# Transposing the q and k rows by DMA, and moving the next sequence's norm and q/k projection, in a two-layer attention and expert kernel

## The chip, the cores and the metric

The kernel runs on one core of one Trainium2 chip. The metric is the device time of one execution in microseconds (us). The core's engines are named as the profile names them: PE is TensorE (PEld its weight loads), DVE is VectorE, ACT is ScalarE, POOL is GpSimd, and SP is SyncE, which here only issues DMAs. A "q" behind an engine's name is its queue, in which DMAs are issued.

## The reference, cut to what matters

For each of 8 sequences of 512 tokens, 128 wide, the reference computes two layers:

```
x  = z
x  = x + attention1(layernorm(x))        # 16 heads of width 8, full softmax, bias after the output projection; it adds its own normed input
x  = x + ffn_block(layernorm(x))
ffn_block(x): h = rms(x);  q, k = rms per head;  causal attention;  first 32 output columns zeroed
              xf = rms(x); router: softmax over 4 experts, the best 2 kept, renormed; four expert networks; first 32 columns zeroed
```

The head width is only 8, so the score products have a short inner dimension, and both attentions need softmax over 512 keys for 16 heads of each sequence.

## The kernel before, in words

**Splitting into rows.** A score must be exact to float32, but the products are done in bfloat16. So each q and k value is split into three bfloat16 parts. `q_tok` and `k_tok` hold, for each token (partition) and head, 64 columns (`ROWS`): six 8-wide groups of parts, whose products sum to the full product, and two columns at `MAX_ROW` that carry minus the row maximum on q's side and ones on k's. Two heads make a pair of 128 columns. Transposed, the pair fills the 128 partitions of `q_t` (rows by tokens) and of `k_t`. `k_t` has an extra dimension of 2: its half 0 has the even head's 64 rows with zeros below, and half 1 has the odd head's 64 rows with zeros above, so that one 128-deep matmul with the pair's `q_t` gives one head's scores. The zeros of `k_t` are written once at the start, on POOL (L541).

**Steps of one attention.** A "score" task (PE L1051, with a causal mask product L1054 in layer 1) computes one tile of 128 queries by up to 512 keys of one head, and DVE takes its negative maximum (`neg_max`, L821). There are 64 tiles (16 heads by 4 blocks) in each layer of each sequence. After 16 tiles (4 heads), a "max_rows" task puts the maxima into `q_t`: PE transposes `q_tok` again (L1065), and ACT copies the result (L662). A "shifted" task (L1078, L1081) computes the transposed scores, already less the maximum, of two heads into a `wide` PSUM buffer, and ACT writes their exponentials to `probs` (L672). A "values" task multiplies them with v (L1093). An attention has 16 steps of two shifted tasks and one values task.

**The "rows" tasks.** Ahead of an attention, four tasks `("rows", layer, what, half)` transpose the tokens' rows. In each, PE makes 16 transposes of 128x128 into a `wide` buffer (L1035). For q, DVE copies the buffer to `q_t` (L809). For k, ACT copies its upper 64 partitions to `k_t` half 0 (L656) and DVE its lower 64 to half 1 (L811). The rows come from "part1" and "part2" (DVE L789, L791, L796, L799, L800), which split q and k, and from "parts_in_rows", in which ACT fills `q_tok` (L647 to L649) and POOL fills `k_tok` (L590 to L592).

**The order of the work.** The order is written out by hand and is the same on all engines, since every engine walks the same list of tasks and does its own part of each. In a steady period, the first half is the layer-1 attention of one sequence (numbered "attention 2" in the tables), and the second half is the layer-0 attention of the next. The score tiles of a half run ahead: layer 0's first 22 tiles are in the first half and layer 1's first 30 in the second. The strings `TILES2` and `TILES1` say how many tiles each step holds. The tables `BESIDE2` (first half) and `BESIDE1` (second half) name the other tasks and the half-step, 0 to 31, behind which each stands. `BESIDE2` holds, as "preparation 1", the next sequence's layer 0: two layernorms ("stats" and "apply", w 0 and 1), the transpose of the result ("norm_t", PE L959, ACT L621), the projection ("qk", PE L1008, ACT L630; "v", L1018), the parts and the rows. `BESIDE1` holds "preparation 2" (layer 1's parts and rows) and the experts, down to the four "down" tasks (PE L1144, DVE L922). Where a half has no attention of its own (at the start and the end), `alone` puts two tiles ahead of each task from a given task on: the tiles may start once `("rows", following, "k", 1)` has been done.

**Waits.** `wide` has two buffers, which the qk, v, rows, shifted and expert tasks share in turn; `score` has two as well. A stats task leaves its variance to POOL, which makes 1/sqrt of it (`rstd`, L568), and "apply" waits for that. SP issues the load of each sequence (L501) once POOL has written `res1`, and each store (L473) once its last down task is through, in a loop of its own.

## Time and profile before

| | us |
|---|---|
| median of 3 runs (1505.44 to 1510.46) | 1506.11 |
| the profiled execution, its own time | 1507.75 |
| span of that profile | 1506.0 |
| PE busy (8370 matmuls) | 1203.4 (80%) |
| DVE busy | 1002.2 (67%) |
| ACT busy | 788.4 (52%) |
| POOL busy | 189.2 (13%) |

The span is the time from the first to the last instruction that the profiler saw, 1.75 us less than the profiled execution's own time. Busy shares are averages over the whole span; the PE's matmuls overlap, so a busy PE is not one at its peak. A row such as "A L1 <- B L2" in a list of waits says how long engine A stood idle in front of its line L1 until B's line L2 released it. Rows of the timeline give the start, the duration, the engine, the line and the operation, "xN" for N of them in a row, and in brackets the idle time before and what ended it. Once the pipeline is filled, the program repeats with a period of 174.00 us, six times over.

### The profile page before, as it was taken

How to read it: one execution, taken by the hardware profiler on the slowest of the kernel's cores; microseconds unless marked ns; L12 is line 12 of the kernel's file. 1: busy time of each engine (PE TensorE's matmuls, PEld its weight loads, DVE VectorE, ACT ScalarE, POOL GpSimd, SP SyncE). 2: the span in 40 equal slices, each digit the busy share in tenths (PEclk: the TensorE clock that was granted, in tenths of full speed). 3: DMA queues.
4: the chain of work that ended last, by engine and by line, in shares of the span. 5: the costliest groups of instructions: out<-in, count | busy, mean ns of one | idle time of the engine just before them, and what ended most of it. 6: DMA issues, size and time to landing. Idle time of an engine off the chain costs nothing.

```text
span 1506.0 us, 22039 instructions
## 1 busy us (share of the span) xinstructions
PE 1203.4 (80%) x8370; PEld 604.0 (40%) x8370; DVE 1002.2 (67%) x2361; ACT 788.4 (52%) x916; POOL 189.2 (13%) x239
## 2 busy tenths in 40 slices
PE   1696589878887888878887888878888788877877
PEld 1333234423444334523354334534345234444544
DVE  1675887786487846796477865877477964654522
ACT  1264275646555574646646564546746475453342
POOL 8103010210020100301012100301002100110000
PEclk8698799989999899999999899999999999988788
DMA  2000000000000000000000000000000000000000
GB/s 68 8 1 8 0 1 1 8 1 0 1 8 8 1 1 8 8 1 1 1 8 8 1 1 7 3 6 1 1 8 1 1 0 1 8 1 1 8 1 7
DMA packets 12630, 7.90 MB, mean 5 GB/s; under 512 B 1129, under 2 KB 12526, under 8 KB 12526
## 3 DMA queue, kind: packets, MB, share of 16 engines
q1 hardware_dynamic: 12526, 6.50, 1.5%
q8 instruction: 68, 1.11, 0.3%
q14 instruction: 36, 0.29, 0.1%
HBM read 4.40 MB, written 2.10 MB: 4 GB/s over the span
## 4 chain that ended last, share of the span: by engine, by line
PE 42%; DVE 29%; issue 12%; ACT 9%; DVEq 4%; POOL 3%; POOLq 0%; DMA 0%; ACTq 0%
DVE neg_max L821 13%; PE score L1051 8%; PE wide L1132 8%; PE pv L1093 7%; PE wide L1078 5%; PE score L1144 4%; DVEq L720 4%; ACT probs L672 4%; DVE n L750 2%; PE turn L959 2%; PE wide L1035 2%; ACT L672 2%; DVE x L922 1%; ACT k_t L656 1%; PE score L1054 1%
## 5 line engine op out<-in xcount | busy, mean ns | idle before, releaser
L821 DVE TENSOR_REDUCE neg_max<-score 128x1 f32<-128x512 f32 (+3 forms) x1024 | 561.0, 585 | 217.7 <-PE score L1054 146.9
L672 ACT ACTIVATE probs<-wide 128x1024 f32<-128x1024 f32 (+3 forms) x512 | 429.0, 863 | 338.8 <-PE wide L1078 200.9
L1051 PE MATMUL score<-k_t,q_t 128*128 128x512 bf16 (+3 forms) x1024 | 363.0, 371 | 155.4 <-DVE neg_max L821 119.0
L1078 PE MATMUL wide<-q_t,k_t 128*128 128x512 bf16 (+3 forms) x1024 | 279.9, 346 | 13.7 <-DVE q_t L809 4.8
L1051 PEld LDWEIGHTS score<-k_t,q_t 128*128 128x128 bf16 x1024 | 99.5, 99 | 476.0 <-DVE neg_max L821 350.6
L1093 PE MATMUL pv<-probs,v_one 128*32 128x512 f32 (+3 forms) x2048 | 237.2, 536 | 1.0 <-ACT probs L672 0.8
L1078 PEld LDWEIGHTS wide<-q_t,k_t 128*128 128x128 bf16 x1024 | 95.9, 100 | 94.7 <-ACT probs L672 25.4
L662 ACT ACTIVATE q_t<-turn 128x1024 bf16<-128x1024 bf16 x64 | 65.4, 1021 | 90.9 <-PE turn L1065 90.4
L1054 PE MATMUL score<-mask_qk,id_b 128*128 128x128 bf16 x512 | 111.8, 224 | 0.0
L1081 PE MATMUL wide<-mask_kq,id_b 128*128 128x128 bf16 x512 | 103.2, 223 | 0.0
L1132 PE MATMUL wide<-att_t,wt 128*128 128x512 f32 x144 | 73.7, 651 | 12.1 <-ACT k_t L656 7.3
L552 POOL TENSOR_TENSOR ms<-mv,eps 128x4 f32<-128x4 f32 x24 | 4.8, 199 | 619.6 <-DVE mv L738 619.6
L694 ACT ACTIVATE room<-wide 128x1024 f32<-128x1024 f32 x48 | 49.1, 1023 | 55.2 <-PE wide L1132 55.0
L922 DVE SCALAR_TENSOR_TENSOR x<-score,wts,x 128x96 f32<-128x96 f32 x128 | 40.7, 318 | 54.6 <-PE score L1144 46.2
L1144 PE MATMUL score<-wt,room 128*128 128x96 f32 x512 | 65.7, 290 | 3.9 <-DVE neg_max L821 2.1
L1093 PEld LDWEIGHTS pv<-probs,v_one 128*32 128x32 f32 x2048 | 41.0, 109 | 68.7 <-issue 58.4
L1132 PE MATMUL wide<-room,wt 128*128 128x512 f32 x128 | 58.3, 598 | 10.6 <-ACT probs L672 8.7
L1144 PEld LDWEIGHTS score<-wt,room 128*128 128x128 f32 x512 | 63.7, 205 | 7.1 <-issue 4.6
L656 ACT ACTIVATE k_t<-wide 64x2048 bf16<-64x2048 bf16 x32 | 59.6, 1868 | 10.9 <-PE wide L1035 10.9
L590 POOL TENSOR_TENSOR k_tok<-rest,part 128x512 bf16<-128x512 f32 x16 | 18.4, 1153 | 367.9 <-DVE part L796 367.9
L811 DVE COPY k_t<-wide 64x2048 bf16<-64x2048 bf16 x32 | 39.2, 1227 | 27.9 <-PE wide L1035 27.7
L678 ACT ACTIVATE o_t<-pv 128x512 f32<-128x512 f32 x64 | 38.4, 600 | 34.2 <-PE pv L1093 34.2
(156 smaller groups left out, 1415.8 us busy)
## 6 DMA issues: line engine op xcount, KB each, us to landing
x<-in_L_attn_z_dram SPq DMA_DIRECT2D x8, 256.0 KB, 2.9
out_dram<-x SPq DMA_DIRECT2D x8, 256.0 KB, 2.3
room<-in_L_ffn_e_l_dram SPq DMA_DIRECT2D x2, 256.0 KB
room<-in_L_ffn_e_up_dram SPq DMA_DIRECT2D x2, 128.0 KB
room<-in_L_ffn_e_w_dram SPq DMA_DIRECT2D x2, 128.0 KB
room<-in_L_ffn_e_l_dram SPq DMA_DIRECT2D x2, 128.0 KB
room<-in_L_ffn_e_down_dram SPq DMA_DIRECT2D x2, 128.0 KB
room<-in_L_attn_w_qkv_dram SPq DMA_DIRECT2D x1, 192.0 KB
```

The lines of the kernel that those rows point to most:

```text
L656: nc.scalar.activation(flat(k_t[layer][0:ROWS, 0, 4 * half:4 * half + 4, :]), flat(wide[buf][0:ROWS, :, :]).bitcast(BF16), ACT.Copy).then_ ...
L662: nc.scalar.activation(flat(q_t[layer][:, 2 * g:2 * g + 2, :]), turn[:, :].bitcast(BF16), ACT.Copy).then_inc(turn_free, 1)
L672: nc.scalar.activation(probs[:, i % RING, 2 * half:2 * half + 2, c0:], wide[buf][:, :, c0:], ACT.Exp).then_inc(wide_free[buf], 1)
L720: dve.drain()
L821: nc.vector.tensor_reduce(neg_max[:, layer, qb, h:h + 1], score[buf][:, 0:width], AX.X, ALU.max, negate=True).then_inc(score_free, 1)
L1051: ins = nc.tensor.matmul(score[buf][:, 0:width], q_t[layer][:, h // 2, P * qb:P * (qb + 1)], k_t[layer][:, h % 2, h // 2, 0:width], start= ...
L1054: ins = nc.tensor.matmul(score[buf][:, P * qb:width], id_b[:, :], mask_qk[:, :], start=False, stop=True)
L1078: ins = nc.tensor.matmul(wide[buf][:, k, c0:], k_t[layer][:, k, pair, P * kb:P * (kb + 1)], q_t[layer][:, pair, c0:], start=True, stop=not ...
L1081: ins = nc.tensor.matmul(wide[buf][:, k, c0:c0 + P], id_b[:, :], mask_kq[:, :], start=False, stop=True)
L1093: ins = nc.tensor.matmul(pv[32 * j:32 * j + 32, c0:], v_one[layer][:, kb, GROUP * g + j, :], probs[:, i % RING, j, c0:], start=(kb == 0), ...
L1132: ins = nc.tensor.matmul(wide[buf][:, a, :], wt[:, at + len(srcs) * a + k, :], moving, start=(k == 0), stop=(k == len(srcs) - 1))
L1144: ins = nc.tensor.matmul(score[buf][:, OUTC * e:OUTC * (e + 1)], hid[source][:, a, P * k:P * (k + 1)], wt[:, at + a, KEPT:], start=(a == 0 ...
```

## The change: transposes by DMA, and a new order at the seam of two periods

The four rows tasks of a layer become one task on SP, with 12 DMA transposes of 128 tokens by 1024 columns each (256 KB): 4 for the even heads' half of `k_t`, 4 for `q_t`, 4 for the odd heads' half. They write all 128 partitions, so `k_tok` is twice as large and holds the zeros itself, which are written once; the memsets of `k_t` are gone. The score tiles of a group of four heads are taken in the order 0, 2, 1, 3 (`head_block`), so that the first 8 tiles need only the even half. PE, DVE and ACT have no rows task any more. POOL writes `k_tok` in six instructions in place of three. New waits: PE at tile 0 for 8 DMAs and at tile 8 for the other 4; POOL, ACT and DVE for the previous transposes out of the buffers that they refill.

The next sequence's stats, apply, norm_t and qk of layer 0 stand in a new part, "next preparation 1", at half-steps 24 to 31 of the second half, beside the down tasks, which are spread a little. Part1, part2, parts_in_rows and rows of layer 0 follow at half-steps 0 and 1 of the first half. In `alone`, the tiles of layer 0 may start after `("norm_t", 1)` and those of layer 1 after `("expert", 3)`. SP walks the same list now. The counting of semaphores (`Slot`, `Now`) is rewritten for an order that isn't periodic at its seams, which issues nothing.

```diff
 BESIDE2 = (
-    (1, "preparation 1", "stats", 0),
-    (3, "preparation 1", "apply", 0),
-    (3, "preparation 1", "stats", 1),
+    (0, "preparation 1", "part1", 0),
+    (1, "preparation 1", "part2", 0),
+    (1, "preparation 1", "parts_in_rows", 0),
+    (1, "preparation 1", "rows", 0),
     (5, "attention 2", "keep_y"),
     (5, "end of attention 1", "group_out", 0, 3),
-    (6, "preparation 1", "apply", 1),
     (7, "end of attention 1", "att_t", 0),
-    (8, "preparation 1", "norm_t", 0),
+    (7, "preparation 1", "v", 0),
...
     (5, "preparation 2", "parts_in_rows", 1),
+    (5, "preparation 2", "rows", 1),
...
+    (24, "next preparation 1", "stats", 0),
     (25, "experts", "down", 0),
-    (29, "experts", "down", 1),
+    (26, "next preparation 1", "apply", 0),
+    (27, "next preparation 1", "stats", 1),
+    (28, "experts", "down", 1),
+    (29, "next preparation 1", "apply", 1),
     (29, "experts", "down", 2),
-    (29, "experts", "down", 3),
+    (30, "next preparation 1", "norm_t", 0),
+    (30, "experts", "down", 3),
+    (31, "next preparation 1", "qk", 0),
...
+def head_block(tile):
+
+    h, qb = divmod(tile, BLOCKS)
+    return GROUP * (h // GROUP) + (0, 2, 1, 3)[h % GROUP], qb
...
-        k_tok = sb("k_tok", [P, BLOCKS, HEADS, ROWS], BF16)
+        k_tok = sb("k_tok", [P, 2, BLOCKS, PAIRS, 2, ROWS], BF16)
...
+                elif name == "rows":
+
+                    layer = args[0]
+                    if not now.first_seq():
+                        sp.wait_ge(wide_full, now.fill("wide", ("shifted", layer, STEPS - 1, 1)) + 1)
+
+                    def k_half(a):
+                        for k in range(BLOCKS):
+                            sp.dma_start_transpose(out=k_t[layer][:, a, :, P * k:P * (k + 1)],
+                                                   in_=k_tok[:, a, k, :, :, :].rearrange("p h b r -> p (h b r)")).then_inc(kt_landed[layer], 16)
+
+                    sp.wait_ge(consts, 2)
+                    sp.wait_ge(ktok_ready[layer], now.seq(1, 1))
+                    k_half(0)
+                    sp.wait_ge(qtok_ready[layer], now.seq(1, 1))
+                    sp.wait_ge(q3_ready[layer], now.seq(1, 1))
+                    for k in range(BLOCKS):
+                        sp.dma_start_transpose(out=q_t[layer][:, :, P * k:P * (k + 1)],
+                                               in_=q_tok[layer][:, k, :, :].rearrange("p h r -> p (h r)")).then_inc(qt_landed[layer], 16)
+                    k_half(1)
...
-                nc.gpsimd.memset(k_t[i][:, :, :, :], 0.0)
                 nc.gpsimd.memset(v_one[i][:, :, :, :], 0.0)
-            link(nc.gpsimd.memset(k_tok[:, :, :, :], 0.0))
+            link(nc.gpsimd.memset(k_tok[:, :, :, :, :, :].rearrange("p a t h b r -> p (a t h b r)"), 0.0))
             for i in range(2):
                 nc.gpsimd.memset(v_one[i][:, :, :, HD:HD + 1], 1.0)
-            nc.gpsimd.memset(k_tok[:, :, :, MAX_ROW:MAX_ROW + 2], 1.0).then_inc(consts, 1)
+                last = nc.gpsimd.memset(k_tok[:, i, :, :, i, MAX_ROW:MAX_ROW + 2].rearrange("p t h r -> p (t h) r"), 1.0)
+            last.then_inc(consts, 1)
...
+                    if not now.first_seq():
+                        pool.wait_ge(kt_landed[layer], now.seq(32 * BLOCKS))
+                    if layer or not now.first_seq():
+                        pool.wait_ge(kt_landed[1 - layer], now.past(("rows", 1 - layer), 32 * BLOCKS))
+                    G = BLOCKS * PAIRS
+                    for a in range(2):
+                        k_rows = k_tok[:, a, :, :, a, 0:MAX_ROW].rearrange("p t h (s d) -> p (t h) s d", d=HD)
+                        p1, p2, r = (m[:, 1, :, :].rearrange("p t (h b d) -> p (t h) b d", b=2, d=HD)[:, :, a, :] for m in (part1, part2, rest))
+                        nc.gpsimd.tensor_tensor(k_rows[:, :, 5, :], r, p2, ALU.subtract)
+                        nc.gpsimd.tensor_copy(k_rows[:, :, 0:5:2, :], p1.unsqueeze(2).broadcast_to([P, G, 3, HD]))
+                        last = nc.gpsimd.tensor_copy(k_rows[:, :, 1:4:2, :], p2.unsqueeze(2).broadcast_to([P, G, 2, HD]))
+                    last.then_inc(ktok_ready[layer], 1)
...
+                        act.wait_ge(qt_landed[layer], now.seq(16 * BLOCKS))
...
-                elif name == "rows":
-
-                    layer, what, half = args
-                    if what == "k":
-                        buf, full, _, _ = wide_of(now)
-                        act.wait_ge(wide_full, full)
-                        nc.scalar.activation(flat(k_t[layer][0:ROWS, 0, 4 * half:4 * half + 4, :]),
-                                             flat(wide[buf][0:ROWS, :, :]).bitcast(BF16), ACT.Copy).then_inc(k_even[layer], 1)
...
+                            dve.wait_ge(res1_ready, now.seq(1))
...
+                        dve.wait_ge(qt_landed[layer], now.seq(16 * BLOCKS))
...
-                    dve.wait_ge(wide_full, full)
-                    if what == "q":
-                        ins = nc.vector.tensor_copy(flat(q_t[layer][:, 4 * half:4 * half + 4, :]), flat(wide[buf][:, :, :]).bitcast(BF16))
-                    else:
-                        ins = nc.vector.tensor_copy(flat(k_t[layer][ROWS:, 1, 4 * half:4 * half + 4, :]),
-                                                    flat(wide[buf][ROWS:, :, :]).bitcast(BF16))
-                    ins.then_inc(wide_free[buf], 1)
...
-                    buf = wide_wait(now)
-                    dst = flat(wide[buf][:, :, :]).bitcast(BF16)
-                    for a in range(4):
-                        pair = 4 * half + a
-                        for k in range(BLOCKS):
-                            ins = nc.tensor.transpose(dst[:, TOKENS * a + P * k:TOKENS * a + P * (k + 1)],
-                                                      src[:, k, 2 * pair:2 * pair + 2, :].rearrange("p h r -> p (h r)"), id_b[:, :])
-                    ins.then_inc(wide_full, 1)
-                    if what == "k":
-                        shared[buf] = (k_even[layer], now.seq(2, half + 1))
...
-                        written(now, ("rows", layer, "k", 1), ("rows", layer, "q", 1))
-                        pe.wait_ge(k_even[layer], now.seq(2, 2))
+                        pe.wait_ge(kt_landed[layer], now.seq(32 * BLOCKS, 16 * BLOCKS))
+                        pe.wait_ge(qt_landed[layer], now.seq(16 * BLOCKS, 16 * BLOCKS))
+                    elif tile == 2 * BLOCKS:
+
+                        pe.wait_ge(kt_landed[layer], now.seq(32 * BLOCKS, 32 * BLOCKS))
...```

Three places show the new order. The first is DVE in the first half of a steady period, from the last tiles ahead of half-step 1 on. Here `bn`, `mv`, `z` and `n` are the next sequence's two norms, `part` and `rest` are part1 and part2. Before:

```order
L821 TENSOR_REDUCE neg_max<-score 128x1 x5
L735 BN_STATS bn<-x 128x6 x4
L738 BN_AGGR mv<-bn 128x2 x4
L821 TENSOR_REDUCE neg_max<-score 128x1 x4
L747 TENSOR_SCALAR z<-x,mv,rstd 128x128 x4
L735 BN_STATS bn<-z 128x6 x4
L738 BN_AGGR mv<-bn 128x2 x4
L821 TENSOR_REDUCE neg_max<-score 128x1 x4
L837 RECIPROCAL rec<-turn 128x16
L839 TENSOR_TENSOR att<-turn,rec 128x4x32
```

And of the change:

```order
L819 TENSOR_REDUCE neg_max<-score 128x1 x2
L796 CAST part<-qk 128x1024
L798 TENSOR_TENSOR rest<-qk,part 128x1024
L819 TENSOR_REDUCE neg_max<-score 128x1 x3
L803 CAST part<-rest 128x1024
L808 MEMSET q_tok 128x64
L809 TENSOR_TENSOR q_tok<-rest,part 128x64x8
L819 TENSOR_REDUCE neg_max<-score 128x1 x8
L835 RECIPROCAL rec<-turn 128x16
L837 TENSOR_TENSOR att<-turn,rec 128x4x32
```

The norms have left this place, and the parts, which stood some 25 rows further on, have taken it.

The second place is PE in the middle of the first half, steps 7 to 9, where the rows tasks stood. Before:

```order
L1035 MATMUL wide<-id_b,q_tok 128x128 x16
L1093 MATMUL pv<-probs,v_one 32x256 x4
L1051 MATMUL score<-k_t,q_t 128x384
L1054 MATMUL score<-mask_qk,id_b 128x128
L1078 MATMUL wide<-q_t,k_t 128x512
L1081 MATMUL wide<-mask_kq,id_b 128x128
L1078 MATMUL wide<-q_t,k_t 128x512
L1081 MATMUL wide<-mask_kq,id_b 128x128
L1078 MATMUL wide<-q_t,k_t 128x512
L1081 MATMUL wide<-mask_kq,id_b 128x128
L1078 MATMUL wide<-q_t,k_t 128x512
L1081 MATMUL wide<-mask_kq,id_b 128x128
```

And of the change (the lines have other numbers there: 1070 is values, 1028 score, 1055 shifted):

```order
L1070 MATMUL pv<-probs,v_one 32x256 x4
L1028 MATMUL score<-k_t,q_t 128x384
L1031 MATMUL score<-mask_qk,id_b 128x128
L1055 MATMUL wide<-q_t,k_t 128x512
L1058 MATMUL wide<-mask_kq,id_b 128x128
L1055 MATMUL wide<-q_t,k_t 128x512
L1058 MATMUL wide<-mask_kq,id_b 128x128
L1055 MATMUL wide<-q_t,k_t 128x512
L1058 MATMUL wide<-mask_kq,id_b 128x128
L1055 MATMUL wide<-q_t,k_t 128x512
L1058 MATMUL wide<-mask_kq,id_b 128x128
```

Only the 16 transposes ahead of the values task have gone; the tiles and the shifted tasks stand as they did.

The third place is PE at the end of the second half, which before held the last three down tasks as one block of 24 matmuls (L1144, x24). Of the change, from the last down task on (1120 is down, 956 a transpose to `turn`, 1001 the q/k projection, 1042 max_rows):

```order
L1028 MATMUL score<-k_t,q_t 128x512
L1031 MATMUL score<-mask_qk,id_b 128x128
L1055 MATMUL wide<-q_t,k_t 128x512 x2
L956 MATMUL turn<-id_f,n 128x128 x4
L1120 MATMUL score<-wt,room 128x96 x8
L1028 MATMUL score<-k_t,q_t 128x128
L1031 MATMUL score<-mask_qk,id_b 128x128
L1028 MATMUL score<-k_t,q_t 128x256
L1031 MATMUL score<-mask_qk,id_b 128x128
L1042 MATMUL turn<-id_b,q_tok 128x128 x8
L1055 MATMUL wide<-q_t,k_t 128x512 x2
L1001 MATMUL wide<-wqkv,n_t 128x256 x4
```

The norm's transpose and the projection now stand between the last shifted tasks of the second half, and the down tasks are one by one.

## Rows read from the trace of the kernel before

**Rows 1.** Busy time by stretch: the first half of a period, and the whole.

```profile
core 0: us, PE busy (x) PEld busy (x) DVE busy (x) ACT busy (x) POOL busy (x), PEclk, DMA share, GB/s
598.60:668.00 69.40, 55.45 (x474) 30.72 (x472) 57.17 (x131) 35.52 (x49) 12.81 (x18) 0.93 0.02 5
...
598.60:772.60 174.00, 145.43 (x1044) 72.41 (x1042) 124.39 (x295) 99.40 (x116) 19.71 (x26) 0.96 0.01 4
```

**Rows 2.** The list of waits, its longest wait of PE.

```profile
PEld score L1051 <- DVE neg_max L821: 350.6, 488, 4.2
```

**Rows 3.** Groups by line, whole span: the instructions of the rows tasks.

```profile
L656 ACT ACTIVATE k_t<-wide 64x2048 bf16<-64x2048 bf16 x32 | 59.6, 1868 | 10.9 <-PE wide L1035 10.9
L1035 PE MATMUL wide<-id_b,q_tok 128*128 128x128 bf16 x512 | 40.6, 245 | 14.7 <-ACT q_tok L649 14.0 <-ACT probs L672 0.6
L811 DVE COPY k_t<-wide 64x2048 bf16<-64x2048 bf16 x32 | 39.2, 1227 | 27.9 <-PE wide L1035 27.7
L809 DVE COPY q_t<-wide 128x2048 bf16<-128x2048 bf16 x32 | 38.7, 1212 | 12.2 <-PE wide L1035 12.2
L1035 PE MATMUL wide<-id_b,k_tok 128*128 128x128 bf16 x512 | 34.7, 222 | 4.7 <-ACT probs L672 3.4 <-DVE q_t L809 1.1
```

**Rows 4.** The chain that ended last: its rows pieces in one first half.

```profile
628.46 1.14 DVE q_t L809
...
630.37 0.93 PE wide L1035 x16
...
634.37 1.83 ACT k_t L656
...
637.28 0.89 PE wide L1035 x16
```

**Rows 5.** DVE's timeline: one instruction group, with POOL busy and with POOL idle.

```profile
624.30 3.83 DVE L750 TENSOR_SCALAR n<-y_new,rstd 128x128 f32<-128x128 f32 x4
...
697.53 0.86 DVE L750 TENSOR_SCALAR n<-y,rstd 128x128 f32<-128x128 f32 x4
```

**Rows 6.** Timelines of DVE and PE: two pieces of the work that moves.

```profile
600.19 1.11 DVE L747 TENSOR_SCALAR z<-x,mv,rstd 128x128 f32<-128x128 f32 x4
...
612.95 1.89 PE L1008 MATMUL wide<-wqkv,n_t 128*128 128x256 f32 x8
```

**Rows 7.** Timelines of PE and POOL: landmarks of one period.

```profile
594.80 0.38 PE L1078 MATMUL wide<-q_t,k_t 128*128 128x512 bf16 x1
...
625.58 1.04 POOL L592 COPY k_tok<-part 128x1024 bf16<-128x1024 bf16 x1
...
639.79 0.38 PE L1051 MATMUL score<-k_t,q_t 128*128 128x512 bf16 x1
...
680.14 1.03 POOL L592 COPY k_tok<-part 128x1024 bf16<-128x1024 bf16 x1
...
731.79 0.22 PE L1051 MATMUL score<-k_t,q_t 128*128 128x128 bf16 x1
```

**Rows 8.** The list of DMA issues: KB each, median us from issue to landing.

```profile
x<-in_L_attn_z_dram SPq DMA_DIRECT2D x8, 256.0 KB, 2.9
```

**Rows 9.** SP queue's timeline: the issue of such a load.

```profile
12.64 0.43 SPq L497 DMA_DIRECT2D x<-in_L_attn_z_dram  x1
```

**Rows 10.** Groups by line: POOL's memsets of `k_t`.

```profile
L541 POOL MEMSET k_t<- 128x8192 bf16 x2 | 13.9, 6929 | 0.0
```

**Rows 11.** The timeline of the start, up to the first score tile.

```profile
33.24 1.11 DVE L747 TENSOR_SCALAR z<-x,mv,rstd 128x128 f32<-128x128 f32 x4 [8.24 <-POOL rstd L568]
...
50.91 1.03 POOL L592 COPY k_tok<-part 128x1024 bf16<-128x1024 bf16 x1
...
58.64 0.59 PE L1051 MATMUL score<-k_t,q_t 128*128 128x512 bf16 x2 [2.20 <-DVE k_t L811]
```

**Rows 12.** PE's timeline: the hole between the first attention and the next tiles.

```profile
123.40 1.06 PE L1093 MATMUL pv<-probs,v_one 128*32 128x512 f32 x8 [0.75 <-ACT probs L672]
...
153.00 1.01 PE L1051 MATMUL score<-k_t,q_t 128*128 128x512 bf16 x2 [2.64 <-issue]
```

201 lines of the change are left out of this document (79 added, 122 removed).

## The prediction

> **What bounds the kernel now.** I read the busy times by stretch first, for one steady period of 174 us, of which there are six. PE is busy for 145.4 us of it and DVE for 124.4; in the first half DVE (57.2 of 69.4 us) is ahead of PE (55.5), and in the second, by difference, PE (90.0 of 104.6) is well ahead of DVE (67.2) [rows 1]. Then the list of waits: PE's longest by far is for DVE's maxima, 350.6 us over the run [rows 2]. So two in-order engines with two score buffers between them hold each other up. PE's work counts everywhere, DVE's mostly in the first half. The groups by line give the price of the rows tasks: 75.3 us of PE, 77.9 of DVE and 59.6 of ACT, for 16 layers of sequences [rows 3]. Last the chain that ended last: in one first half it runs through four rows pieces, 4.8 us in all [rows 4], and through three like them (3.9 us) in the second half. So the rows lie on the path, and 8.7 us by the chain stands beside 9.4 by PE's busy time (75.3/8).
>
> **The rows leave three engines.** PE is in order and meets the transposes with work queued behind them. I take its whole 9.4 us per period as gained. DVE's 9.7 and ACT's 7.4 go as well (77.9/8, 59.6/8); part of that is the idle time of PE behind the copies, about 2.5 us a period. Since tiles keep their places, other waits will fill some of it: I take 1.0 us. Ends: 8.7 and 12.
>
> **The norms and the projection move over the seam.** Out of the first half go on DVE two groups of BN_STATS and BN_AGGR and two of applying, of 1.1 us each [rows 6] and by estimate as much for the statistics, so some 4.8 us; on PE the projection's 1.9 us [rows 6] and the norm's transpose, 0.6. The first half is DVE's, so I take 4.5 us off it. The same instructions land in the second half, where PE rules: 2.5 us of PE in full, and 1.5 to 2.3 of DVE's 4.8, since DVE has 37 us to spare there but PE waits for a tile whenever DVE is held in front of it. That is 4.0 back, and a gain of 0.5. Ends: a loss of 3 (no gain in the first half beyond PE's 2.5, all 4.8 of DVE's on the path behind), a gain of 2 (the spread down tasks leave no hole).
>
> **Part1 and part2 come earlier**, into steps 0 and 1, which hold 7 and 4 tiles. DVE is held there by 4 us that stood among fewer tiles; PE waits 1 to 2 us more, and I charge 1.4. ACT's `q_tok` copies wait behind part2 there, with the exponentials queued behind them, as they did before.
>
> **POOL and DVE no longer meet.** The four instructions of L750 take 3.83 us while POOL fills `k_tok` and writes `res1`, and 0.86 at a place where POOL is idle [rows 5]. POOL's fill now comes ten half-steps earlier; `res1` (two adds) still follows the statistics directly. I take 1.5 of the 3.0 us. Ends: 0 and 3. POOL's six instructions for three move the same elements; nothing but the DMAs waits for them, and a rstd behind them is ten half-steps away.
>
> Sum for a steady period: 9.4 + 1.0 + 0.5 - 1.4 + 1.5 = **11 us**, so 66 for the six.
>
> **The DMAs.** Tile 0 waits for 8 transposes, tile 8 for 4 more. In the period shown, the first half starts at 594.8 and layer 0's tile 0 runs at 639.8, 45 us later; a first half shorter by about 9 leaves 36. The parts now begin with the half. By DVE's and POOL's durations `k_tok` is full some 12 us in, as against 625.6 + 1.0 - 594.8 = 31.8 before [rows 7]. So 24 us are left. For layer 1, `k_tok` is full at 681.2 and tile 0 runs at 731.8 [rows 7], less 4.7 of rows: 46 us are left. No row shows a transposing DMA. The nearest is the load of `x`, of the same 256 KB, 2.9 us from issue to landing [rows 8], and 0.43 us of issue [rows 9]. If they overlap like loads, eight take 7 x 0.43 + 2.9 = 5.9 us; one after the other, 23.2, which just fits into 24. Twice the load's price is the far end, since a transpose writes in pieces. I take 2 us each, between the row's two readings: 16 us for eight, hidden in both layers. If that cover goes, each us per DMA above 3.0 costs 8 us for each sequence of layer 0. SP has nothing else to issue between but a load and a store that are wanted tens of us later.
>
> The Trainium skill (VectorE: DVE Perf Modes, "The three transpose paths") speaks against this change: it prices a 128x128 bf16 transpose by DMA at 1309 ns beside TensorE's 390 and advises TensorE. By it, as an estimate, one of these DMAs of eight such blocks would take 10.5 us, eight of them 84; that is 60 and 38 us too long in the two layers, and the time would be about 2180 us. Its page Advanced Engine Details and Errata ("X-Bar Transpose (TRN2)") says instead that such DMAs are as fast as regular ones. No row here can decide between the two.
>
> **Start and ends.** DVE waits 8.24 us for the first rstd, which stands behind POOL's memsets. Two of `k_t` go, 13.9 us [rows 10], and the one of `k_tok` doubles to the size of one of them (3.5 more), so POOL is free some 10 us earlier, and all but about 1.3 of that wait goes: -7. From a full `k_tok` to tile 0 it took 58.6 - 51.9 = 6.7 us [rows 11]; now 8 x 2 and the landing, 18: +11. In the hole between 124.5 and 153.0 [rows 12], the next sequence's norms, projection and rows stood beside the previous one's. Now the parts start at once, the DMAs land near 146, and the norm chain ends before: -7, with +2 for the same tasks at the first second half. Layer 1's rows there: -4.7. The last of the full periods has no next sequence, so nothing comes back in its second half: -4. In the last experts the rows go too, but six tiles fewer stand between tasks: -3. Together about -12.7.
>
> The profiled execution took 1507.75, 1.6 above the median of the runs. Its span is 1506.0; less 66 and 12.7 it is 1427.3, and with the 1.75 around it, less the 1.6 to the median, about **1428 us**.
>
> **The rivals.**
> *A. DVE and ACT keep the pace.* The rows were partly covered. Only what the chain shows of them goes (8.7), the parts cost 2, and the moved tasks cost 2.5 more than they return: some 4.5 us a period. For it: PE's waits for maxima [rows 2]. Against it: DVE loses more than PE does. Time 1506 - 27 - 8 = **1471**.
> *B. The transposing DMAs are slow.* The new wait at tile 0 takes the place of the rows tasks. At twice the load's price, 5.8 us, eight take 46: 22 us too long in layer 0, nothing in layer 1. Seven sequences wait so (154), and the start costs 8 x 3.8 = 30 more: 1428 + 184 = **1612**. The break-even is where 7 x (8c - 24) + 8 x (c - 2) = 78, at c = 4.1 us each. For it: no row shows such a DMA, and it rearranges every element; the first page named is this rival, at a higher price still. Against it: the load's 2.9 holds the whole way from HBM.
> *C. It comes out even*: gains as in A with a stall of some 5 us a period, within 0.3% of **1506** (0.3%, 4.5 us, is about what a measurement of this kernel can tell from no change).
>
> PE's granted clock is 0.96 in the period and 0.93 in its first half [rows 1]. A PE that idles more in the first half could lose a few hundredths more of it, up to 3 us a period; this is in the range, not in the sum.
>
> **How the numbers follow.** The forecast has 0.66, A 0.12, B 0.16, C 0.04; 0.02 is left for a gain between C and A. Faster by over 0.3% is 0.66 + 0.12 + 0.02 = 0.80, same 0.04, slower 0.16. With the better ends, a period gains 15 to 16 us and the sides 18: 1396. With the worse, it gains 4 to 5, which is A, and the clock takes 1 more: 1476. From 1394 to 1478 leaves out B and C, 0.2 in all.
>
> **What would show it.** The period should be near 163 us, and no wait of PE for k_t or q_t transposes at tile 0 in steady periods; one would be B. The time from a first transpose's issue to the landing of the eighth should be below 24 us. The first half should shrink by 9 to 10 us, the second by 1 to 2, and L752 (L750 before) should come below 3 us. A second half that grows, or a first that shrinks by less than 6, is A. At the start the first rstd should come some 7 us earlier, and tile 0 some 4 later. A DMA above 4.1 us, or a period above 174, would make the forecast wrong.

## The result, and the profile after

The changed kernel takes **1496.96 us**, the median of 5 runs (1495.85 to 1500.06); beside it the kernel before took 1508.8. The ratio is 0.9929, 95% interval 0.9908 to 0.9949: faster, but by 0.7% where 5.2% had been forecast. The profiled execution took 1500.06 us. Of the kernels below, one execution of `e3` took 3517 us, in a slow state, and is left out of its numbers.

The span and the busy times from the page of the profile, and PE's granted clock in 40 slices of the span, in tenths:

```profile
span 1498.3 us, 20159 instructions
PE 1160.1 (77%) x7346; PEld 546.3 (36%) x7346; DVE 918.7 (61%) x2297; ACT 731.4 (49%) x884; POOL 186.0 (12%) x286
PEclk8598699999898999989899999989999899978788
```

DVE and ACT lost 83.5 and 57.0 us, about what the rows tasks held [rows 3]. PE lost 43.3, where they had held 75.3. And the steady period is what it was: the output stores of three successive sequences are issued at 762.92, 936.21 and 1110.69, in the mean 173.9 us apart.

Busy time by stretch, of the kernel before and then of the changed one. The cut is PE's first block of transposed scores of each attention (L1055, before L1078). Each pair has the first half and then the second half of the same period; the columns are those of [rows 1].

```profile
594.80:667.90 73.10, 58.93 (x502) 32.12 (x499) 60.46 (x146) 37.78 (x51) 12.81 (x18) 0.93 0.02 5
667.90:768.80 100.90, 86.50 (x545) 40.29 (x544) 63.92 (x150) 61.61 (x64) 6.90 (x8) 0.98 0.01 3
```

```profile
592.70:660.40 67.70, 52.92 (x424) 25.95 (x423) 51.15 (x117) 32.34 (x47) 10.98 (x17) 0.92 0.30 51
660.40:767.60 107.20, 88.77 (x493) 40.56 (x492) 62.99 (x170) 60.08 (x64) 9.70 (x15) 0.94 0.18 33
```

The first half shrank by 5.4 us and PE's busy time in it by 6.0; that DVE lost 9.3 there bought nothing more, and DVE's idle time grew by 3.9. The second half grew by 6.3: PE is busy for 2.3 us longer although it lost more work than it got, and its clock went from 0.98 to 0.94. By step, the second half is shorter up to step 11 (3.2 us in sum, mean of five), and its last four steps grew from 27.1 to 36.3 us. Of these 9.2 us about 5.0 are PE's busy time (the moved tasks, and 6.8 us more at the low clock) and 4.5 its waits: 2.3 more for DVE's `x` and 1.9 more for its maxima (means of the five periods, from the traces).

What stands there. First PE's timeline of the kernel before, then of the changed one: the down tasks (L1144, now L1120) and the waits behind them.

```profile
744.33 2.00 PE L1144 MATMUL score<-wt,room 128*128 128x96 f32 x16 [0.36 <-DVE neg_max L821]
...
748.00 0.23 PE L1051 MATMUL score<-k_t,q_t 128*128 128x128 bf16 x1 [1.41 <-DVE x L922]
...
755.85 5.53 PE L1144 MATMUL score<-wt,room 128*128 128x96 f32 x48
...
762.97 0.28 PE L1051 MATMUL score<-k_t,q_t 128*128 128x256 bf16 x1 [1.47 <-DVE x L922]
```

```profile
733.73 0.28 PE L1028 MATMUL score<-k_t,q_t 128*128 128x256 bf16 x1 [1.27 <-DVE neg_max L819]
...
734.68 2.99 PE L1120 MATMUL score<-wt,room 128*128 128x96 f32 x16 [0.36 <-ACT probs L673]
...
739.52 0.29 PE L1028 MATMUL score<-k_t,q_t 128*128 128x128 bf16 x1 [1.32 <-DVE x L920]
...
749.06 1.92 PE L1120 MATMUL score<-wt,room 128*128 128x96 f32 x16
...
752.57 0.39 PE L1028 MATMUL score<-k_t,q_t 128*128 128x512 bf16 x1 [0.94 <-DVE x L920]
...
756.81 0.28 PE L1028 MATMUL score<-k_t,q_t 128*128 128x256 bf16 x1 [1.48 <-DVE x L920]
...
762.96 0.28 PE L1028 MATMUL score<-k_t,q_t 128*128 128x256 bf16 x1 [1.48 <-DVE x L920]
```

Two things are to be seen. Spread out, the down tasks have four waits for DVE's `x` in place of two (5.2 us for 2.9). And the first down task takes 2.99 us where a later one takes 1.92: PE's granted clock is 0.50 there, 1.2 GHz, just behind waits of 1.27 and 0.36 us. The row of that stretch, and that of the last four steps of the kernel before, all at 2.4 GHz (a granted clock of 1.00):

```profile
735.50:745.70 10.20, 8.62 (x38) 4.01 (x38) 5.35 (x17) 2.19 (x3) 0.00 (x0) 0.50 0.00 1
```

```profile
742.00:768.80 26.80, 22.69 (x178) 13.21 (x177) 17.96 (x48) 10.73 (x11) 0.00 (x0) 1.00 0.04 11
```

The list of waits, answering [rows 2], with the wait for `x`, in the kernel before and then in the changed one:

```profile
PE score L1051 <- DVE x L922: 22.6, 16, 1.6
```

```profile
PEld score L1028 <- DVE neg_max L819: 348.8, 470, 3.4
...
PE score L1028 <- DVE x L920: 37.1, 28, 1.6
```

**The DMAs** were a little cheaper than taken: 13 us for eight, where 16 had been forecast. The list of issues (it gives no size for them, and 3.4 is the median of us to landing), SP's timeline, POOL's last fill of `k_tok`, and PE's tile 0 of layer 0:

```profile
k_t<-k_tok SPq DMA_TRANSPOSE x128, 3.4
...
q_t<-q_tok SPq DMA_TRANSPOSE x64, 3.4
```

```profile
601.29 0.61 POOL L598 COPY k_tok<-part 128x512 bf16<-128x512 bf16 x1
...
601.99 5.48 SPq L490 DMA_TRANSPOSE k_t<-k_tok  x4
607.56 5.41 SPq L499 DMA_TRANSPOSE q_t<-q_tok  x4
...
632.10 0.39 PE L1028 MATMUL score<-k_t,q_t 128*128 128x512 bf16 x1
```

Four are issued in 5.4 us, so 1.36 us apart, and the eighth has landed 13 us after the first was issued, 17 us ahead of tile 0, which waits for nothing. The Trainium skill (VectorE: DVE Perf Modes, "The three transpose paths") has 1309 ns for a 128x128 block by DMA. Here eight such blocks land in 3.4 us, and DMAs of eight follow each other in 1.36, 0.17 us a block. For this use its page Advanced Engine Details and Errata ("X-Bar Transpose (TRN2)"), as fast as regular DMAs, is much the nearer one: the load of `x` lands in 3.0.

The start, answering [rows 11]:

```profile
26.04 1.11 DVE L749 TENSOR_SCALAR z<-x,mv,rstd 128x128 f32<-128x128 f32 x4 [1.56 <-POOL rstd L570]
...
44.86 0.61 POOL L598 COPY k_tok<-part 128x512 bf16<-128x512 bf16 x1
...
48.12 0.38 SPq L481 DMA_DIRECT2D x<-in_L_attn_z_dram  x1
48.62 5.47 SPq L490 DMA_TRANSPOSE k_t<-k_tok  x4
...
61.69 1.01 PE L1028 MATMUL score<-k_t,q_t 128*128 128x512 bf16 x2 [22.86 <-issue]
```

The first rstd comes 7.2 us earlier, and tile 0 3.1 later. Of the 16.2 us between a full `k_tok` and tile 0, 3.1 are SP's: in its order the load of the next `x`, which waits for `res1`, stands ahead of the transposes.

### The profile page after: what moved, and what is told of

It reads as the page before. It is cut to its first block, busy times and chain, and to the rows that moved or that the text cites. A ratio compares the mean times of both kernels' runs of the same rounds, so it can differ in the third digit from the quotient of the medians.

```text
span 1498.3 us, 20159 instructions
## 1 busy us (share of the span) xinstructions
PE 1160.1 (77%) x7346; PEld 546.3 (36%) x7346; DVE 918.7 (61%) x2297; ACT 731.4 (49%) x884; POOL 186.0 (12%) x286
## 4 chain that ended last, share of the span: by engine, by line
issue 42%; PE 24%; DVE 17%; POOL 6%; ACT 5%; DVEq 3%; SPq 1%; POOLq 1%; DMA 1%; ACTq 0%
DVE neg_max L819 8%; PE score L1028 6%; PE pv L1070 4%; PE wide L1108 3%; PE wide L1055 3%; DVEq L720 3%; ACT probs L673 3%; POOL rstd L570 2%; PE score L1120 2%; PE turn L956 1%; POOL k_tok L597 1%; PE wide L1001 1%; DVE x L920 1%; PE turn L1042 1%; DVE rest L798 1%
## 5 line engine op out<-in xcount | busy, mean ns | idle before, releaser
L819 DVE TENSOR_REDUCE neg_max<-score 128x1 f32<-128x512 f32 (+3 forms) x1024 | 562.4, 585 | 283.1 <-PE score L1031 177.7
L673 ACT ACTIVATE probs<-wide 128x1024 f32<-128x1024 f32 (+3 forms) x512 | 427.5, 865 | 339.0 <-PE wide L1055 196.3
L1028 PE MATMUL score<-k_t,q_t 128*128 128x512 bf16 (+3 forms) x1024 | 370.6, 379 | 195.5 <-DVE neg_max L819 127.7
L1028 PEld LDWEIGHTS score<-k_t,q_t 128*128 128x128 bf16 x1024 | 102.2, 101 | 527.8 <-DVE neg_max L819 348.8
L1055 PE MATMUL wide<-q_t,k_t 128*128 128x512 bf16 (+3 forms) x1024 | 280.7, 348 | 8.7 <-ACT probs L673 6.7
L1070 PE MATMUL pv<-probs,v_one 128*32 128x512 f32 (+3 forms) x2048 | 243.7, 549 | 0.2
L1055 PEld LDWEIGHTS wide<-q_t,k_t 128*128 128x128 bf16 x1024 | 96.7, 100 | 89.5 <-ACT probs L673 32.0
L1031 PE MATMUL score<-mask_qk,id_b 128*128 128x128 bf16 x512 | 113.9, 228 | 0.0
L1058 PE MATMUL wide<-mask_kq,id_b 128*128 128x128 bf16 x512 | 103.7, 223 | 0.0
L920 DVE SCALAR_TENSOR_TENSOR x<-score,wts,x 128x96 f32<-128x96 f32 x128 | 40.7, 318 | 69.6 <-PE score L1120 61.5
L596 POOL TENSOR_TENSOR k_tok<-rest,part 128x256 bf16<-128x256 f32 x32 | 21.2, 664 | 494.9 <-DVE part L803 494.9
L1120 PE MATMUL score<-wt,room 128*128 128x96 f32 x512 | 68.6, 293 | 4.1 <-ACT room L694 1.9
L1120 PEld LDWEIGHTS score<-wt,room 128*128 128x128 f32 x512 | 65.7, 207 | 8.9 <-ACT probs L673 3.0
L554 POOL TENSOR_TENSOR ms<-mv,eps 128x4 f32<-128x4 f32 x24 | 4.8, 199 | 506.4 <-DVE mv L740 506.4
L1070 PEld LDWEIGHTS pv<-probs,v_one 128*32 128x32 f32 x2048 | 41.5, 110 | 69.9 <-issue 61.2
L1031 PEld LDWEIGHTS score<-mask_qk,id_b 128*128 128x128 bf16 x512 | 52.0, 102 | 10.0 <-issue 6.7
L956 PE MATMUL turn<-id_f,n 128*128 128x128 f32 x96 | 18.8, 330 | 44.7 <-DVE n L752 35.1
## 6 DMA issues: line engine op xcount, KB each, us to landing
x<-in_L_attn_z_dram SPq DMA_DIRECT2D x8, 256.0 KB, 3.0
out_dram<-x SPq DMA_DIRECT2D x8, 256.0 KB, 2.3
room<-in_L_ffn_e_l_dram SPq DMA_DIRECT2D x2, 256.0 KB
```

The source lines that it names most:

```text
L673: nc.scalar.activation(probs[:, i % RING, 2 * half:2 * half + 2, c0:], wide[buf][:, :, c0:], ACT.Exp).then_inc(wide_free[buf], 1)
L819: nc.vector.tensor_reduce(neg_max[:, layer, qb, h:h + 1], score[buf][:, 0:width], AX.X, ALU.max, negate=True).then_inc(score_free, 1)
L920: ins = nc.vector.scalar_tensor_tensor(out=x1[:, k, KEPT:], in0=score[buf][:, OUTC * e:OUTC * (e + 1)], scalar=wts[:, k, e:e + 1], in1=x1[ ...
L1028: ins = nc.tensor.matmul(score[buf][:, 0:width], q_t[layer][:, h // 2, P * qb:P * (qb + 1)], k_t[layer][:, h % 2, h // 2, 0:width], start= ...
L1031: ins = nc.tensor.matmul(score[buf][:, P * qb:width], id_b[:, :], mask_qk[:, :], start=False, stop=True)
L1055: ins = nc.tensor.matmul(wide[buf][:, k, c0:], k_t[layer][:, k, pair, P * kb:P * (kb + 1)], q_t[layer][:, pair, c0:], start=True, stop=not ...
```

## The experiments

All kernels are edits of the changed one, except where "before" is said; the text calls them `e1` and so on. In the table "total" is the median time in us, and the ratio is to the kernel before, run beside it. The other columns are worked out from the traces: means over five steady periods, cut at ACT's first exponential of each half. "1st" and "2nd" are the two halves, and "low" is the time per period at 1.2 GHz. PE's busy time stands where the trace holds all matmuls; in the others about 110 are missing.

```
kernel                     total  ratio (95%)              period  1st    2nd    low   PE busy
before                     1506   1                        174.3   73.4  100.9  13.6  145.5
changed                    1497   0.9929 (0.9908-0.9949)   174.2   67.2  106.9  20.5  140.7
e4_dma_only                1500   0.9929 (0.9905-0.9953)   171.6   73.4   98.2  21.2
e5_move_only               1557   1.0312 (1.0295-1.0330)   181.8   72.3  109.5  17.8
e1_downs_together          1491   0.9880 (0.9865-0.9895)   173.7   68.2  105.5  21.9
e2_norm_early              1483   0.9823 (0.9808-0.9837)   171.0   68.6  102.4  17.8
e3_early_and_together      1460   0.9705 (0.9665-0.9745)   167.4   67.9   99.5  15.0  138.2
e8_six_more_dmas           1532   1.0177 (1.0150-1.0203)   175.1   67.6  107.4  23.2  142.0
e7_parts_later             1493   0.9908 (0.9882-0.9934)   171.8   69.7  102.1  16.4  139.0
e6_tiles_into_rows_place   1454   0.9655 (0.9625-0.9685)   167.0   64.6  102.4  13.7  137.1
e9_early_together_tiles    1444   0.9576 (0.9540-0.9613)   164.7   64.2  100.5  12.3
e10_lighter_start          1447   0.9605 (0.9572-0.9638)   166.1   65.7  100.4  15.0
e12_res1_later             1447   0.9602 (0.9569-0.9635)   166.2   65.2  101.0  17.0
e11_second_half_tiles      1427   0.9477 (0.9440-0.9515)   163.5   64.6   98.9  10.2
e15_second_half_flat       1431   0.9466 (0.9396-0.9536)   163.7   64.5   99.2  16.4
e14_tables_only            1439   0.9549 (0.9510-0.9589)   164.6   63.6  101.0   5.4
e13_res1_after_norm        1412   0.9368 (0.9330-0.9405)   160.6   62.5   98.1   4.7
e16_before_new_table       1507   0.9985 (0.9960-1.0010)   174.0   74.9   99.1  16.4  146.5
e17_dma_best_without_move  1474   0.9779 (0.9732-0.9827)   168.5   73.9   94.6  17.1  138.6
```

The last columns give a way to split a period. In the six complete traces with DMAs, PE's busy time less half of the low time is 130.0 to 130.8 us; in the two with rows on PE, 138.7 and 138.3. So at one clock the rows are worth about 8 us of PE's busy time a period, a us at 1.2 GHz costs half a us of it, and what is left of the period are PE's waits. Before: 138.7 + 6.8 of clock + 28.8 of waits. Changed: 130.4 + 10.3 + 33.5. **The rows gave 8.3, the clock took 3.5 of it back, and new waits 4.7.**

That is a split of PE's time, and the whole feels less of the clock than PE does. The kernel before ran 41 times beside these experiments, with spans from 1497.0 us at a granted clock of 0.937 to 1512.5 at 0.922: 47 us more at 1.2 GHz for 15.5 us. A line through all 41 gives 0.29 us of span for each us at the low clock, and `e9` and `e12` below, the same order in the steady periods, give 0.32. So of the 6.9 us more at 1.2 GHz, some 2 are lost to the period, as an estimate, and the waits that the new order made take the other 6. The last four steps of the second half hold most of them. In what follows the clock is priced at 0.29.

**The two halves of the change, apart.** `e4_dma_only` puts norm, projection and parts back into the first half (parts at half-steps 11 and 12, the DMAs behind them) and the down tasks back to back:

```diff
-    (0, "preparation 1", "part1", 0),
+    (1, "preparation 1", "stats", 0),
...
+    (11, "preparation 1", "part1", 0),
...
+    (12, "preparation 1", "rows", 0),
...
-    (24, "next preparation 1", "stats", 0),
```

> The DMA half of the change alone: rows by DMA, but norm, projection and parts of the next sequence back at their old places in the first half (parts at half-steps 11 and 12, the DMAs after them), down tasks as before. Theory 1: the rows are worth what PE lost less the clock, 3.2 us in the second half and about as much in the first; but k_tok is then full only some 30 us into the first half, the DMAs land 14 us later, and tile 0 waits 2 to 4 us for them. Period about 171, whole about 1482 us. The recorded forecast (rows worth 10.4 us a period, and no wait) would give a period of 163.6 and 1433 us. A third case: tile 0 waits so long (over 6 us) that the period is 174 or more, 1506 us.

The period is 171.6, as expected. PE's tile 0 waits for the DMAs (its timeline, behind POOL's last fill at 627.25; it waits for 2.3 to 3.3 us in the steady periods):

```profile
627.25 0.61 POOL L598 COPY k_tok<-part 128x512 bf16<-128x512 bf16 x1
...
640.92 0.50 PE L1028 MATMUL score<-k_t,q_t 128*128 128x512 bf16 x1 [2.89 <-issue]
```

The 2.7 us gained, 2.9 of this wait and 2.2 for 7.6 us more at the low clock make 7.8, near the 8.3 that the rows held. The whole came to 1500 us and not to the expected 1482: the start, the hole behind the first attention and the last layer-1 attention of a full period took 4.0, 6.4 and 3.3 us more than before.

`e5_move_only` keeps the rows on PE, DVE and ACT at their old places, in the changed order, spread down tasks and early parts included:

```diff
+    (15, "preparation 1", "rows", 0, "q", 0),
...
-    (5, "preparation 2", "rows", 1),
+    (11, "preparation 2", "rows", 1, "q", 0),
```

> The other half alone: rows transposed on PE and copied by DVE and ACT as before, at their old places, but norm and projection of the next sequence beside the down tasks and the parts at the start of the first half, as in the changed kernel. Theory 1: the second half grows by its end (+9.2 us, a little less if the clock holds), the early parts cost 2.3, and the first half gets back PE's 2.5 and part of DVE's 4.8, some 5: period about 180, whole about 1545 us. The recorded forecast (the move gives 0.5 and the missing overlap 1.5, the parts cost 1.4) would give a period of 173.4 and 1502 us.

181.8: the new order by itself costs 7.6 us a period and 3.1% in all, where the forecast's terms gave a small gain. The first half gave 1.1 back and the second took 8.6. With the DMAs there it costs 2.6 (171.6 to 174.2). Of the 5.0 between these two prices, 2.9 is the wait at tile 0, which the move takes away.

**What crowds the end of the second half.** `e1_downs_together`:

```diff
-    (28, "experts", "down", 1),
...
+    (29, "experts", "down", 1),
     (29, "experts", "down", 2),
+    (29, "experts", "down", 3),
...
-    (30, "experts", "down", 3),
```

> The changed kernel, with the last three down tasks back to back again (beside half-step 29), as before the change. Both traces cut at PE's first block of probabilities of each half give: first half 73.1 -> 67.2 us, second half 100.9 -> 107.1, and all of the growth stands in its last eight half-steps (27.1 -> 36.3). Theory 1: of these 9.2 us 2.5 are the moved PE work, some 2.5 are stalls, since each down task is now followed by its own wait for DVE's x (1.3 to 1.5 us, four in all instead of two), and some 3.3 are a stretch of 10.2 us at half the clock that was not there before. Then the last eight half-steps come to 34 us or less, the period from 174 to about 171.5, the whole to 1480 us, and less if the half clock goes as well. Rival: the norm's DVE work holds PE up wherever the down tasks stand; then the period stays within 0.5 us of 174 and the whole within 4 us of 1497.

Only 0.5: for the period this is the rival's value, though the whole fell by 6 us, more than its 4. The two added stalls for `x` did go: `e1`'s list of waits has 21.1 us in 15 waits of PE's L1028 for `x`, where the changed kernel has 37.1 in 28, and in the last four steps they fell from 5.2 to 2.8 us. But these steps got only 1.4 us shorter, as PE now waits 1.05 us for ACT's `n_t` in front of the max_rows transposes and 0.4 longer for maxima, and the first half grew by 1.0 with 2.7 us more of it at the low clock. `e2_norm_early`:

```diff
+    (17, "next preparation 1", "stats", 0),
+    (18, "next preparation 1", "apply", 0),
...
+    (19, "next preparation 1", "stats", 1),
...
+    (21, "next preparation 1", "apply", 1),
...
-    (24, "next preparation 1", "stats", 0),
+    (24, "next preparation 1", "norm_t", 0),
...
+    (25, "next preparation 1", "qk", 0),
...
```

> The changed kernel, with the next sequence's statistics and norm beside half-steps 17 to 21 of the second half, its transpose at 24 and its projection at 25, instead of 24 to 31. DVE is busy for 11.1 of the 26.8 us from half-step 19 to 24. Theory 1: DVE's part of the moved work costs PE waits only because it stands among the tiles and down tasks at the end; among the experts it is hidden. The last eight half-steps come to some 32 us instead of 36.3, half-steps 19 to 24 grow by at most 1, the period to about 170.5, the whole to about 1474. Rival: what is moved costs the same wherever it stands in the second half (PE's own time and its clock); then the period stays within 1 us of 174 and the whole near 1497.

3.2 us less a period, with steps 6 to 9, beside the experts, 2.2 longer in sum and the last four 6.2 shorter. So the norm's place is worth something. Both together:

> Both of the edits of the first two experiments: norm beside half-steps 17 to 25 of the second half, down tasks back to back. Alone they took 3.2 and 0.5 us from the period. If the down tasks' stalls are worth 2 us, as counted in the trace, and the first edit only failed to show it because the low clock stayed, the period comes to 168 to 170.5 and the whole to 1465 to 1479 us; if the spread down tasks cost nothing, the period is 170.5 to 171.5 and the whole 1478 to 1485.

167.4: together 6.8 us where they had 3.7 apart, the second half back from 106.9 to 99.5, and its time at the low clock from 10.9 to 4.1. The two edits are worth more together than the sum of each alone: with the norm gone from these steps nothing took the place of the stalls for `x`, and PE's waits in the last four steps fell to 2.8 us, from 8.5 in the changed kernel.

**The DMAs put off, to test the cover.** `e8_six_more_dmas` issues six more of the same DMAs ahead of the q ones, into a tile that nothing reads.

```diff
+                    for _ in range(2):
+                        for k in range(3):
+                            sp.dma_start_transpose(out=twice[:, k, :, :], in_=k_tok[:, 0, k, :, :, :]...)
+                        sp.wait_ge(twice_landed, 48 * count[0])
```

> The changed kernel with six more transposing DMAs in each layer of each sequence, between the first four and the q ones: the same source, into a tile that nothing reads, three and three, each three waited for by the queue. They put off the landing of the first eight by some 13 us (six times 1.36 us of issue and two waits of 2 to 3). In the changed kernel's period shown the eight have landed some 21 us before tile 0 of layer 0. Theory 1: the DMAs lie off the path in steady periods, and contention of their packets costs nothing: period 174.2 plus at most 0.3, start and first halves +13 once or twice, whole 1497 to 1525 us. Rival: the DMAs are what took the gain (they hold up engines or each other, 30% of the DMA time in the first half): then six more on twelve cost a period 3 us or more, whole above 1530.

The period grew by 0.9, of which the clock would be 0.8 (2.7 us more of it low), so the DMAs cost nothing there that can be told from noise. The whole grew by 35 us, more than I expected, by the start (12), the first and second layer-0 attention (10 and 5) and the layer-1 attention of the seventh sequence (3): where nothing covers them they count in full. (The cover is 17 us; the 21 of the expectation was misread.)

**The tables of tiles.** `e6` changes one string of `e2`, and `e7` moves its parts to half-steps 4 and 5. `e9`, `e10`, `e11` and `e15` start from `e3`, `e14` from the changed kernel, `e16` from the kernel before, `e17` from `e4`.

```diff
-TILES2 = '7444 6223 1002 4063'
+TILES2 = '6444 4222 4444 2033'      (e6, e9, e11 to e15)
+TILES2 = '4445 4323 4444 2033'      (e10)
-TILES1 = '6246 2343 3363 8768'
+TILES1 = '6246 3454 4454 5556'      (e11, e13, e14, e16, e17)
+TILES1 = '6246 4555 5554 4444'      (e15)
```

> The kernel with the early norm, with the first half's table of tiles per step changed from 7444 6223 1002 4063 to 6444 4222 4444 2033: steps 8 to 11 held almost none, since the rows tasks stood there; DVE is busy for 5.9 of their 11.4 us, but for 12.8 of 13.1 in steps 4 to 7 and 23.6 of 25.7 in steps 12 to 15. Theory 1: the gain of DVE's share of the rows was lost because the table left its hole empty. The first half falls by 2 to 4 us, the period to 167 to 169, the whole to 1452 to 1470. Rival: PE is full in steps 8 to 11 and pays for each tile there what DVE gets back: period within 1 us of 171.0, whole near 1483.

> The kernel with the early norm, with part1, part2, the fill of k_tok and the DMAs at half-steps 4 and 5 of the first half instead of 0 and 1. The first two steps grew by 3.1 us with them (6.6 to 9.7), steps 2 and 3 shrank by 0.4. Theory 1: DVE is full there, so their 4 us on it are paid for wherever seven tiles and two copies meet; at half-steps 4 and 5 they meet fewer: the period falls by 1 to 2 us from 171.0, whole 1466 to 1475. The DMAs then land some 15 us later, still ahead of tile 0. Rival: they only move the same wait: period 171.0 within 0.5, whole 1480 to 1486.

`e6` gives 4.0 us, all in the first half: steps 8 to 11 take 3.2 more and the last four 5.3 less. 1.7 of the 4 are the clock (5.9 us less of it low in that half). `e7` loses 0.8: the first two steps give 2.8, the next two take 4.4. So there the parts cost no less than at the start of the half.

> Early norm, down tasks back to back, and the first half's table 6444 4222 4444 2033, all three. If the three causes are separate, the period is 167.4 (the first two) less the 4.0 of the table, 163.4 us, the forecast's own 163, and the whole about 1437 us. If they are one and the same slack, counted twice, the period stays above 166 and the whole above 1453.

> As e9, but with the first half's table 4445 4323 4444 2033: fewer tiles where part1 and part2 stand. The first two steps took 8.7 to 9.7 us with six or seven tiles in step 0 beside part1 and 6.6 without the parts. If DVE is what they wait for there, the first four half-steps fall to some 7.5 us and the period by 0.5 to 1.5 below e9's. If not, the tiles cost the same in steps 1 to 6, and the two are alike within 0.5.

> As e9, but with the second half's table 6246 3454 4454 5556 instead of 6246 2343 3363 8768: eight tiles of the last four steps go ahead of and among the experts, where DVE is busy for 11 of 27 us but PE is nearly full. If PE's waits for maxima in the last four steps are what is left there, the period falls by 1 to 3 us below e9's. If PE's own time rules, each tile costs the same where it goes: alike within 0.7.

`e9` comes to 164.7, where the two gains in full would give 163.4. `e10` is 1.4 above it, of which 2.7 us more at the low clock make 0.8, so lighter first steps gain nothing. `e11` is 1.2 below `e9`. The two profiled runs stand 10.7 us apart, 5.9 by five periods and 3.8 by the last layer-0 attention. The same table in other company:

> The changed kernel with both new tables of tiles (first half 6444 4222 4444 2033, second 6246 3454 4454 5556) and nothing else: norm and projection still beside half-steps 24 to 31, down tasks spread. The first half falls by 4.0 as with the early norm; the second had its last four steps overfull with 29 tiles, three down tasks and the norm, and has 21 tiles there now. If the tiles that stand there are half of what crowds it, the second half falls by 3 to 5 and the period to 165.5 to 167.5, whole 1443 to 1458. If the down tasks and the norm crowd each other whatever the tiles, only the first half falls: period 170, whole 1472.

> As e11, with the second half's table flatter still, 6246 4555 5554 4444. e11 took 1.6 us off the second half, 1.8 from its last four steps and 2.8 from the steps ahead of the experts, and gave 2.6 back in the steps before. If there is more in it, the period falls by up to 1 below 163.5; if PE is full where the tiles go, it stays within 0.7 or rises.

> The kernel before with only the second half's new table of tiles, 6246 3454 4454 5556. If the gain of the tables is one that the kernel before could have had without the change, the second half falls as in e14 (5.9 us) and the whole to about 1470. If it comes from what the change had crowded and from the clock that fell there, the kernel before has little to win: its second half has 3.4 us at half the clock, where the changed one has 10.9; period 172.5 to 175, whole 1493 to 1511.

With both tables alone, the norm and the down tasks left where the change put them, the period falls by 9.5 us. Its time at the low clock falls from 20.5 to 5.4, which is worth some 4.4 of them. The flatter one (`e15`) brings nothing over `e11` in the median. One of its four executions, though, took 1416 us at a granted clock of 0.930, where `e11` takes 1427 at 0.929, and the other three had 0.913 to 0.916; so it may be the better order at an equal clock. The kernel before gains nothing from the second half's table (0.9985), so that part of the gain is not one that it had left lying. The first half's table was not run on it; the rows tasks stand there in the steps that it fills.

**DVE beside POOL.** `e12` moves `res1` in the table, and was no change at all in the steady periods: POOL has nothing between the two places and runs ahead. `e13` adds the wait to `e11` as well:

```diff
-    (13, "preparation 1", "res1"),
+    (18, "preparation 1", "res1"),
...
+                    if now.past(("apply", 3)):
+                        pool.wait_ge(n_ready[1], now.past(("apply", 3)))
```

> As e9, but with POOL's two adds of res1 beside half-step 18 instead of 13. In every kernel so far one group of four of DVE's applying instructions takes 2.9 us in the first half and 1.1 in the second, and in the trace it lies exactly over POOL's two adds of res1, while the fill of k_tok is done ten us before. If the meeting with res1 alone makes it long, it falls to 1.1, and since DVE is busy for 12.9 of 13.1 us in these steps the period falls by 1 to 2 us below e9's. If DVE's time is not what they wait for, it is alike within 0.4. If the fill of k_tok was the cause, the group stays at 2.9.

> As e11, but with POOL's adds of res1 beside half-step 18 and behind a wait for DVE's last applying instruction of the first half. The run with the table entry alone was the same program as e9 in the steady periods, as POOL has nothing between the two places and runs ahead; it stood 1.5 us a period from e9 by PE's clock alone. Now the two cannot meet: DVE's four applying instructions fall from 2.9 to 1.1 us. If DVE sets the pace of steps 4 to 7 (busy 12.9 of 13.1 us there), those steps take 11.3 us instead of 12.9 and the period falls by 1 to 2 from e11's 163.5, less or more by 1.5 for the clock. If not, the steps stay at 12.9.

The timelines of DVE and POOL, of the changed kernel and then of `e13`:

```profile
621.45 2.90 DVE L752 TENSOR_SCALAR n<-y_new,rstd 128x128 f32<-128x128 f32 x4
...
621.38 1.27 POOL L554 TENSOR_TENSOR res<-x,z 128x512 f32<-128x512 f32 x1
622.80 1.27 POOL L554 TENSOR_TENSOR res<-res,b_proj 128x512 f32<-128x512 f32 x1
```

```profile
591.84 0.86 DVE L754 TENSOR_SCALAR n<-y_new,rstd 128x128 f32<-128x128 f32 x4
...
592.85 1.26 POOL L554 TENSOR_TENSOR res<-x,z 128x512 f32<-128x512 f32 x1 [1.11 <-DVE n L754]
```

The four instructions fall from 2.90 to 0.86 us, and steps 8 to 11 take 13.3 us for 14.6. Steps 4 to 7 stayed at 12.9, which the expectation had wrong: PE's waits behind the group lie in the steps after it. The period fell by 2.9: 1.3 in these steps, and 1.6 is what the clock would give (10.2 to 4.7 us low). `e13` is **the best version: 1411.7 us**, a ratio of 0.9368 (0.9330 to 0.9405).

**Is the move worth anything?** `e17` gives the DMA-only kernel the new `TILES1` and the late `res1`; `TILES2` was left as it is, as tile 0 waits for the DMAs already; whether the new one would gain there was not run.

> Rows by DMA with norm and projection at their old places, the second half's new table and res1 behind DVE's last apply: the best that the DMAs give without the move over the seam, as the first half's table has to stay (tile 0 already waits 2.9 us for the DMAs there). If the move is worth something, this stays above e13's 160.6: the DMA-only period of 171.6 less 1.3 to 2 for res1 and 1 to 5 for the table and the clock, 165 to 169, whole 1452 to 1480. If the move is worth nothing, it reaches 161 and 1415.

168.5, against 160.6 with the move: once the order suits it, the move is worth 7.9 us a period, the first half's tiles and DVE's norm together, and 3.6 of it come by the clock (17.1 us low against 4.7). In the order of the change it was worth -2.6, the spread down tasks included.

## Why the prediction was wrong, by its own steps

The forecast was 1428 us, with 1394 to 1478 as its range; it was 1497. The sum had 11 us for each of six periods; five of them gave 0.1 each, and the last one 5.3 where 7 was forecast.

- **The rows leave PE, 9.4 a period.** Right in kind: 8.3 at one clock. It never showed as such, because the clock and the waits changed too.
- **PE waits less behind the copies, 1.0, and the first half gets 4.5 us of DVE back.** This step failed first. PE's time and DVE's were added in one stretch: 4.7 of rows and 4.5 of norm, a first half shorter by 9 to 10. It is shorter by 6.2, with PE's waits unchanged (14.4 and 14.5 us). PE's waits for the copies into `q_t` and `k_t`, 2.7 a period, did go, but others came in their place. Of DVE's 9.3 us 3.9 became idle time of its own, as the tiles stood where the old table had put them and left steps 8 to 11 nearly empty: DVE is busy for 5.4 of their 11.4 us. A new table brought 4.0 (`e6`), 1.7 of it by the clock.
- **The moved tasks cost 4.0 in the second half.** This is the step with the largest miss: the half's last four steps grew by 9.2, 4.5 of them by waits. The norm was priced by its busy time against DVE's 37 free us in the whole half; but those lie beside the experts, and the norm stood among tiles and down tasks. `e2` and `e3` bring 7.4 us of the second half back by order alone. The end "the spread down tasks leave no hole" was taken the wrong way round: they made two more waits for `x`, 2.3 us.
- **The clock**, up to 3 us a period "in the range, not in the sum": 13.6 to 20.5 us at 1.2 GHz, 3.5 us of PE's busy time and some 2 of the period. It should have been in the sum, since the trace of before showed the low clock behind waits of PE, and the change put waits where there had been none.
- **The parts, 1.4.** The first two steps took 2.3 more and the next two 0.5 less: about 1.8.
- **POOL and DVE, 1.5.** The group went from 3.83 [rows 5] to 2.90, 0.9. What it still met was `res1`, as `e13` shows.
- **The DMAs, 16 us for eight, hidden.** Right: 13 us, hidden in both layers in steady periods. Rival B is refuted, and with it the higher price behind it.
- **Start and ends, -12.7.** The rstd came 7.2 earlier and tile 0 3.1 later (forecast 7 and 4), the hole gave 4.8 of its 5. The first second half that lost layer 1's rows grew by 1.1 where 4.7 was to go, and the last experts gave 0.4 instead of 3.

Of the rivals, A had the signs that came (a second half that grows, a first that shrinks by about 6), but it still kept 4.5 us a period. C had the number, by a stall on DMAs that wasn't there.

## What stays open

Which of PE's waits brings the low clock isn't settled: in the steady periods of before, changed, `e13` and `e14`, each stretch at 1.2 GHz follows one with waits of PE, and fewer such stretches came with the crowding gone, but no run changed a wait alone. The price of 0.29 us is a fit over executions of one kernel, and an estimate for the others. `e9` and `e12` have the same steady order and stand 1.5 us a period apart, with 12.3 and 17.0 us at the low clock; so differences of a us between two runs say nothing about order. The new order of heads and POOL's six instructions, which every edit of the changed kernel keeps, were not tried alone. A version of `e13` with spread down tasks was not run.
